# Graph attention on one Trainium2 core: each phase's first half is worked inside the turn of the phase before

## The chip, the cores and the metric

The kernel runs on one core of a Trainium2 chip, in one launch. The metric is the device time of the whole kernel in microseconds, of which a change touches one stage. The engines are named as the profile names them: PE is TensorE, DVE is VectorE, ACT is ScalarE, POOL is GpSimd and SP is SyncE.

## What is computed

Four graph layers follow each other over 3,125 nodes with 128 features, each with a residual and a layer norm. Only the last one is touched by the change. It is attention over 53,125 edges of the list plus one loop for each node, in four heads of 32 features:

```python
loop = jnp.arange(n, dtype=edge_index.dtype)
src = jnp.concatenate([edge_index[0], loop]); dst = jnp.concatenate([edge_index[1], loop])
h = (x @ W.T).reshape(n, heads, out_ch)
e = einsum('ehc,hc->eh', h[src], att[:, :out_ch]) + einsum('ehc,hc->eh', h[dst], att[:, out_ch:])
e = leaky_relu(e, 0.2)
alpha = exp(e - segment_max(e, dst)[dst])
alpha = alpha / maximum(segment_sum(alpha, dst)[dst], 1e-10)
out = segment_sum(h[src] * alpha[..., None], dst) + bias
x = layernorm(x + out)
```

Edges come sorted by dst, so the edges of one node are neighbours in the list.

## The kernel before

**Units and phases.** The edges are cut into 440 units of up to 128 edges (TU), each unit within one tile of 128 nodes. 32 units make a phase (GP), and there are 14 phases (PHASES), the last with 24 units. In a phase an edge's place in its unit is the partition, and four heads by 32 units are 128 columns.

**What a phase does.** The work of a phase has two halves. The first half makes the logits. DVE's `segments` (L1467 to L1483) makes flags from the sorted list: where a node's run begins and ends, and where a run goes on across units. `node_values` (L1485) makes one-hots of all 32 units in one instruction (L1487, `ohT`). PE's `spread` (L948 to L957, the matmuls are L956) multiplies them with the nodes' values in two lots of 16 units, each in two groups of 8 with a register load ahead, and DVE reduces each lot to `f8` (L1492). PE transposes the loop's logits (L994), which ACT keeps as `self_l` (L659). DVE adds the value that came with the gathered rows (L1535, after a wait for the gathers) and makes the leaky relu (L1536), PE transposes the result (L998) and DVE copies it (L1539). The second half is the softmax along the runs: two scans for the maximum (L1541, L1542), a row of unit ends through PE (`to_row`, L973), scans over it, a column back through PE (`to_col`, L976), ACT's exponentials (L664, L665), the same with sums (L1574 to L1596), a reciprocal (L1605), and the weights, which PE transposes (L1023, L1024) and ACT keeps as `ab_e` (L670).

**What follows a phase.** ACT weighs the gathered rows of each unit with four instructions, one for each head (`weigh`, L654). DVE makes a one-hot for each unit (`ones_for`, L1465). PE adds both products of a unit into the sums that stay in its banks (`node_sums`, L968 and L969). Weighted rows and one-hots each have a ring of 16 units (WR), so a unit's slot is free once the unit 16 before it is summed. POOL gathers the rows of the source nodes, one unit for each instruction (L492), into a ring of 96 units (GR), and waits there for the sum of the unit 96 before. After a phase, DVE scales one column of the sums that two phases share (L1612), and PE's first sums of the next phase but one wait for that (`rescaled`).

**What sets the order.** Every engine has one list, written by hand and worked in order. In turn p the engines do all of phase p, and between its steps they do the weighing and sums of phase p-1, in six groups of units (S_GROUPS, with 12, 5, 5, 4, 3 and 3 units). Every step of a phase that goes through PE uses the same bank, `scratch`: PE may write a step when the step before has been read (`scratch_free`, semaphore `scratch_read`), nine steps for each phase (STEPS). Seven times a phase DVE tells PE that an operand is there (READY, `operand_ready`).

## Time and profile before

| | us |
|---|---|
| median of 3 runs | 2579.05 |
| lowest and highest | 2577.96, 2579.22 |
| the profiled execution, its own time | 2575.72 |
| its span in the trace | 2573.9 |
| attention: first gather to last sum, in that span | 1760.6 to 2536 |

The span runs from the first to the last instruction. In a row of the timeline the columns are the start, the time (of all instructions that the row merges), engine, line, operation, what it writes and reads, how many, and in brackets how long the engine was idle before and what ended that. PEld is PE's loading of weights. In the answer by stretches each engine has its busy time and its number of instructions, then comes the granted clock of TensorE as a share of 2.4 GHz.

### The profile page before, as it was taken

The page shows a single profiled execution, that of the slowest core. Times are in us where ns is not written, and L with a number is a line of the kernel's source. Part 1 is how long each engine was busy: PE and PEld are TensorE (multiplying, and loading weights), DVE is VectorE, ACT ScalarE, POOL GpSimd, SP SyncE. Part 2 cuts the span into 40 slices and gives each one's busy share as a digit, 9 for nine tenths or more (in the row PEclk, how much of TensorE's full clock was granted, in tenths as well). Part 3 has the DMA queues.
Part 4 walks back from the last instruction along what each step waited for, and adds up shares of the span by engine and source line. Part 5 has one row for each costly group of instructions (what it writes and reads, how often), then busy time and mean ns, then how long its engine had stood idle before and what let it go on. Part 6 is the DMA issues. An engine that isn't in the chain of part 4 may idle for free.

```text
span 2573.9 us, 30846 instructions
## 1 busy us (share of the span) xinstructions
PE 1804.2 (70%) x6492; PEld 1197.8 (47%) x6492; DVE 1191.1 (46%) x4897; ACT 816.6 (32%) x2587; POOL 1281.9 (50%) x1347
## 2 busy tenths in 40 slices
PE   7677677666679989996666666652566776767774
PEld 3334444443344444443343334331465675656764
DVE  4299988885344333401111111133554455544455
ACT  4144334332232323340000000000444655446554
POOL 1277777777100000017777777724777765655200
PEclk9897777877789989985555555555555555555555
DMA  7133333332303132152212222113223222222000
GB/s 231 66 99 100 94 93 94 93 93 87 121 1 159 60 153 113 60 222 53 53 52 53 52 53 53 53 32 98 70 70 85 70 61 58 60 71 56 21 1 26
DMA packets 77229, 201.84 MB, mean 78 GB/s; under 512 B 28114, under 2 KB 38411, under 8 KB 73748
## 3 DMA queue, kind: packets, MB, share of 16 engines
q0 software_dynamic: 42528, 87.58, 13.6%
q1 hardware_dynamic: 24532, 89.77, 9.3%
q10 hardware_dynamic: 10016, 22.65, 2.4%
q8 instruction: 71, 1.16, 0.2%
q14 instruction: 82, 0.67, 0.1%
HBM read 149.41 MB, written 50.49 MB: 78 GB/s over the span
## 4 chain that ended last, share of the span: by engine, by line
PE 44%; DVE 25%; DMA 13%; issue 7%; POOL 7%; ACT 3%; DVEq 0%; SPq 0%; ACTq 0%; POOLq 0%
DMA big<-typed_table,code_cols 12%; PE PS L882 10%; PE PS L968 9%; POOL big L477 6%; DVE big L1225 5%; PE PS L789 4%; PE PS L721 3%; DVE big L1223 3%; DVE big L1224 3%; PE PS L969 3%; PE PS L956 2%; PE PS L782 2%; DVE big L1231 2%; PE PS L694 2%; ACT big L654 1%
## 5 line engine op out<-in xcount | busy, mean ns | idle before, releaser
L477 POOL DMA_INDIRECT big<-typed_table,code_cols x880 | 835.7, 950 | 851.3 <-DMA typed_table<-work 486.3
L789 PE MATMUL PS<-big 128*128 128x128 f32 x1760 | 544.1, 431 | 275.7 <-DMA big<-typed_table,code_cols 257.0
L789 PEld LDWEIGHTS PS<-big 128*128 128x128 f32 x1760 | 377.1, 280 | 449.9 <-issue 448.4
L492 POOL DMA_INDIRECT big<-gat_table,src_cols x440 | 436.7, 993 | 269.2 <-PE PS L969 105.1
L1231 DVE TENSOR_SCALAR big<-count_f,rel 128x128 f32<-128x128 f32 x880 | 186.9, 291 | 524.1 <-PE PS L789 524.1
L968 PE MATMUL PS<-big 128*128 128x128 f32 x880 | 340.3, 491 | 72.4 <-ACT big L654 68.5
L654 ACT ACTIVATE big<-big,xT 128x32 f32<-128x32 f32 x1760 | 375.3, 307 | 0.0
L968 PEld LDWEIGHTS PS<-big 128*128 128x128 f32 x880 | 236.5, 329 | 89.3 <-issue 89.1
L782 PE MATMUL PS<-big 128*128 128x416 bf16 x611 | 192.6, 431 | 109.3 <-DVE big L1225 71.6
L969 PEld LDWEIGHTS PS<-xT,big 128*128 128x128 f32 x880 | 240.4, 333 | 0.0
L1225 DVE TENSOR_SCALAR big<-count_h,hT 128x400 bf16<-128x400 f16 x611 | 222.7, 365 | 0.0
L543 ACT ACTIVATE big<-PS 128x416 uint16<-128x416 f32 x196 | 101.4, 517 | 316.2 <-PE PS L782 295.1
L969 PE MATMUL PS<-xT,big 128*128 128x4 f32 x880 | 188.0, 284 | 0.0
L636 ACT ACTIVATE buf<-PS,bcol 128x1536 f32<-128x1536 f32 x1 | 1.5, 1541 | 559.0 <-PE PS L789 559.0
L1223 DVE TENSOR_SCALAR big<-laneb,hT 128x128 bf16<-128x128 bf16 x611 | 155.6, 255 | 43.4 <-PE PS L782 43.1
L782 PEld LDWEIGHTS PS<-big 128*128 128x128 bf16 x611 | 67.1, 110 | 213.9 <-issue 178.7
L1224 DVE TENSOR_SCALAR big<-count_f,hT 128x16 bf16<-128x16 f32 x611 | 156.1, 255 | 0.0
L882 PE MATMUL PS<-big,rows 128*128 128x512 f32 (+1 forms) x350 | 144.1, 562 | 15.3 <-DVE big L1366 15.3
L956 PE MATMUL PS<-hT,buf 128*128 x440 | 66.0, 199 | 112.2 <-DVE buf L1487 76.4
L882 PE MATMUL PS<-big,xn 128*128 128x512 f32 (+1 forms) x350 | 140.1, 553 | 2.2 <-DVE big L1366 2.1
L610 ACT ACTIVATE big<-big 128x512 f32<-128x512 uint16 (+1 forms) x168 | 91.3, 571 | 102.4 <-PE PS L882 102.4
L1366 DVE CAST big<-big 128x512 f32<-128x512 uint16 (+1 forms) x182 | 67.1, 390 | 120.7 <-PE PS L882 120.5
(319 smaller groups left out, 1676.2 us busy)
## 6 DMA issues: line engine op xcount, KB each, us to landing
big<-counts SPq DMA_DIRECT2D x12, 3328.0 KB, 10.4
typed_table<-work SPq DMA_DIRECT2D x50, 512.0 KB, 2.6
counts<-big ACTq DMA_DIRECT2D x49, 416.0 KB
buf<-rel_rows SPq DMA_DIRECT2D x14, 1040.0 KB, 5.8
big<-typed_table,code_cols POOLq DMA_INDIRECT x880
big<-gat_table,src_cols POOLq DMA_INDIRECT x440
gat_table<-rows SPq DMA_DIRECT2D x5, 330.0 KB, 3.1
out_dram<-rows SPq DMA_DIRECT2D x4, 320.0 KB
```

What stands on the lines that cost most here:

```text
L477: pool.indirect_dma_start(g[:, u % SG, :], None, typed_table, bass.IndirectOffsetOnAxis(ap=code_cols[:, u:u + 1], axis=0)).then_inc(arrive ...
L492: pool.indirect_dma_start(gg[:, u % GR, :], None, gat_table, bass.IndirectOffsetOnAxis(ap=src_cols[:, u:u + 1], axis=0)).then_inc(arrived[ ...
L654: last = act.activation(wm[:, u % WR, here], gg[:, u % GR, here], ACT.Copy, scale=ab_e[:, GP * h + u % GP:GP * h + u % GP + 1])
L782: pe.matmul(PSB[:, ds(where, 1), SLOT_AT:SLOT_AT + CCOLS].rearrange("p a c -> p (a c)"), low_hot[:, v % AR, :], hot[:, v % AR, :], start=F ...
L789: pe.matmul(PS[:, ds(tile * P, P)], g[:, b, :], one[:, u % SR, :], start=False, stop=True, skip_group_check=True).then_inc(sum_done[k], 1)
L882: pe.matmul(bank(n % 2, w), table[:, s * P:(s + 1) * P], ct[:, t % CT, 0:w], start=(s == 0), stop=(s == SRC_TILES - 1)).then_inc(cast_used, 1)
L968: pe.matmul(PS[:, ds(tile * P, P)], wm[:, u % WR, :], one3[:, u % WR, :], start=False, stop=True, skip_group_check=True)
L969: pe.matmul(PS[:, ds(tile * HEADS + BETA_AT, HEADS)], one3[:, u % WR, :], by_head(ab_e[:, P:2 * P])[:, :, u % GP], start=False, stop=True, ...
L1223: dve.tensor_scalar(low_hot[:, v % AR, :], laneb[:, :], lo4[:, v:v + 1], None, ALU.is_equal)
L1224: dve.tensor_scalar(hot[:, v % AR, WCOLS:CCOLS], lane[:, 0:DEG], rel4[:, v:v + 1], None, ALU.is_equal)
L1225: dve.tensor_scalar(hot[:, v % AR, 0:WCOLS], count_h[:, :], key4[:, v:v + 1], None, ALU.is_equal).then_inc(hot_ready, 1)
L1231: dve.tensor_scalar(one[:, u % SR, :], lane, rel7[:, u:u + 1], None, ALU.is_equal).then_inc(one_ready[k], 1)
```

## The change

Names first: `step_of` and `operand_of` count the steps by name, since a turn's nine steps are now a mix of two phases (MIXED): those of turn p's own softmax, and `spread0`, `spread1`, `self` and `logits` of phase p+1. The turn of the last phase has the five softmax steps alone (BACK), and the four first steps of phase 0 stand ahead of the loop (FRONT).

- PE does the spreads, the transpose of the loop's logits and that of the logits for phase p+1 within turn p, between groups of sums of phase p-1. The registers of a lot's 16 units are loaded at once.
- DVE does the reduces, the added values and the leaky relu (`edge_logits`, with its wait for the gathers of phase p+1) and the copy of the logits for phase p+1 within turn p. At the end of turn p it makes the flags and the one-hots `ohT` of phase p+2. The flags on one partition (`row_flags`) are made in turn p itself.
- The tiles that live across turns have two buffers each, the second in `work`.
- The groups of sums are 4, 6, 6, 6, 5 and 5 units. DVE makes the one-hots of a phase's group 0 at the end of the turn before its sums.
- ACT does two groups of weights ahead of the exponentials, and the copy of the weights comes ahead of the last group.
- The scaling of the shared column is done a turn later, before the first sums of the next phase.

```diff
-S_GROUPS = (12, 5, 5, 4, 3, 3)
+FRONT = ("spread0", "spread1", "self", "logits")
+BACK = ("carry_top", "back_top", "carry_sum", "back_sum", "weights")
+MIXED = ("carry_top", "back_top", "spread0", "spread1", "carry_sum", "self", "back_sum", "logits", "weights")
+S_GROUPS = (4, 6, 6, 6, 5, 5)
 assert TU % 8 == 0 and WUP % AN == 0 and PAD_DST // WIN == WINS - 1 and 4 * TURN == GP * PHASES and sum(S_GROUPS) == GP
+
+
+def step_of(p, name, skipped=()):
...
+        same, reset = ([take(P + 2) for take in (vee, extra)] for _ in range(2))
+        in_first, in_last, off_first, off_last, final, logit, self_l = ([take(P) for take in (vee, extra)] for _ in range(7))
+        f8, ab_e = ([take(2 * P) for take in (vee, extra)] for _ in range(2))
+        cur = vee(P)
...
+            keep_self(0)
             for p in range(PHASES):
-                act.wait_ge(scratch_ready, STEPS * p + 3)
-                act.activation(self_l, scratch(0, P), ACT.Copy).then_inc(scratch_read, 1)
-                if p > 0:
-                    for q in range(3):
-                        weigh(group_units(p - 1, q))
+                weigh(p - 1, 0)
+                weigh(p - 1, 1)
                 act.wait_ge(exp_in, p + 1)
                 act.activation(ew, ew, ACT.Exp)
                 act.activation(few_e, few[:, 0:12], ACT.Exp).then_inc(exp_done, 1)
-                if p > 0:
-                    for q in range(3, 6):
-                        weigh(group_units(p - 1, q))
-                act.wait_ge(scratch_ready, STEPS * p + 9)
-                act.activation(ab_e, scratch(0, 2 * P), ACT.Copy).then_inc(scratch_read, 1)
-                act.wait_ge(scratch_read, STEPS * p + 9)
-            weigh(phase_units(PHASES - 1))
+                weigh(p - 1, 2)
+                if p + 1 < PHASES:
+                    keep_self(p + 1)
+                weigh(p - 1, 3)
+                weigh(p - 1, 4)
+                act.wait_ge(scratch_ready, step_of(p, "weights"))
+                act.activation(ab_e[p % 2], scratch(0, 2 * P), ACT.Copy).then_inc(scratch_read, 1)
+                weigh(p - 1, 5)
+                act.wait_ge(scratch_read, step_of(p, "weights"))
+            for q in range(6):
+                weigh(PHASES - 1, q)
...
+            def spread(p, name, units):
+                scratch_free(p, name)
+                pe.load(regs[0:len(units)], tile7[0:1, units[0]:units[0] + len(units)])
...
+                if q == 0 and p > 0:
+                    pe.wait_ge(rescaled, p)
...
+            pe.wait_ge(banks_zero, 2)
+            spreads(0)
+            turn_self(0)
+            turn_logits(0)
+            for p in range(PHASES):
+                more = p + 1 < PHASES
+                pe.wait_ge(operand_ready, operand_of(p, "carry_top"))
+                scratch_free(p, "carry_top")
                 to_row(0, top_f[:, P - 1:P])
                 to_row(P, top_b[:, 0:1]).then_inc(scratch_ready, 1)
-                sums_between(2)
-                pe.wait_ge(operand_ready, ready + 4)
-                scratch_free()
+                node_sums(p - 1, 0)
+                pe.wait_ge(operand_ready, operand_of(p, "back_top"))
+                scratch_free(p, "back_top")
                 to_col(0, m_out[:, 0:P])
                 to_col(1, m_out[:, P:2 * P]).then_inc(scratch_ready, 1)
-                sums_between(3)
-                pe.wait_ge(operand_ready, ready + 5)
-                scratch_free()
+                node_sums(p - 1, 1)
+                if more:
+                    spreads(p + 1)
+                node_sums(p - 1, 2)
+                pe.wait_ge(operand_ready, operand_of(p, "carry_sum"))
+                scratch_free(p, "carry_sum")
                 to_row(0, sum_f[:, P - 1:P])
                 to_row(P, sum_b[:, 0:1]).then_inc(scratch_ready, 1)
-                sums_between(4)
-                pe.wait_ge(operand_ready, ready + 6)
-                scratch_free()
+                if more:
+                    turn_self(p + 1)
+                node_sums(p - 1, 3)
+                pe.wait_ge(operand_ready, operand_of(p, "back_sum"))
+                scratch_free(p, "back_sum")
                 to_col(0, s_out[:, 0:P])
                 to_col(1, s_out[:, P:2 * P])
                 to_col(2, s_out[:, 2 * P:3 * P]).then_inc(scratch_ready, 1)
-                sums_between(5)
-                pe.wait_ge(operand_ready, ready + 7)
-                scratch_free()
+                if more:
+                    turn_logits(p + 1)
+                node_sums(p - 1, 4)
+                pe.wait_ge(operand_ready, operand_of(p, "weights"))
+                scratch_free(p, "weights")
                 pe.transpose(scratch(0, P), ab[:, 0:P], identf[:, :])
                 pe.transpose(scratch(P, P), ab[:, P:2 * P], identf[:, :]).then_inc(scratch_ready, 1)
-            pe.wait_ge(rescaled, PHASES - 1)
-            pe.wait_ge(scratch_read, STEPS * PHASES)
-            for u in range(GP * (PHASES - 1), TU, 8):
-                node_sums(range(u, u + 8))
+                node_sums(p - 1, 5)
+            pe.wait_ge(scratch_read, step_of(PHASES - 1, "weights"))
+            for q in range(6):
+                node_sums(PHASES - 1, q)
...
+                dve.wait_ge(rel_in[k], 16 * (p // 2 + 1))
+                dve.tensor_scalar(ohT, rel_all[k][:, :, 0:P], pcol[:, 0:1], None, ALU.is_equal).then_inc(hotT_ready, 1)
+
+            def row_flags(p):
...
+            def edge_logits(p):
+                nu = len(phase_units(p))
+                dve.wait_ge(arrived[p % 3], 16 * (2 * len(range(p % 3, TU, SG)) + GP * (p // 3) + nu))
+                dve.wait_ge(operand_ready, operand_of(p, "self"))
+                s0 = GP * (p % 3)
+                link(dve.tensor_tensor(by_head(pre)[:, :, 0:nu], gg[:, s0:s0 + nu, FEAT:TROW].rearrange("p u h -> p h u"),
+                                       by_head(f8[p % 2][:, 0:P])[:, :, 0:nu], ALU.add))
+                dve.scalar_tensor_tensor(out=cur, in0=pre, scalar=0.2, in1=pre, op0=ALU.mult, op1=ALU.max).then_inc(operand_ready, 1)
+
+            def keep_logits(p):
+                dve.wait_ge(scratch_ready, step_of(p, "logits"))
+                dve.tensor_copy(logit[p % 2], scratch(0, P)).then_inc(scratch_read, 1)
+
+            def rescale(p):
+                if p > 0:
+                    col = dve.value_load(first_col[0:1, p:p + 1], min_val=0, max_val=PADN - 1)
+                    dve.wait_ge(sums3, GP * p)
+                    dve.tensor_scalar(PS[:, ds(col, 1)], PS[:, ds(col, 1)], back_s[:, 2:3], None, ALU.mult).then_inc(rescaled, 1)
...
+            segments(0)
+            keep_spread(0, 0, 16)
+            keep_spread(0, 1, 16)
+            node_values(0)
+            edge_logits(0)
+            keep_logits(0)
+            segments(1)
...
+                dve.wait_ge(scratch_read, step_of(p, "logits"))
+                dve.tensor_tensor_scan(top_f, reset[k][:, 0:P], logit[k], -LOW, ALU.add, ALU.max)
+                dve.tensor_tensor_scan(top_b[:, ::-1], reset[k][:, P:0:-1], logit[k][:, ::-1], -LOW, ALU.add, ALU.max).then_inc(operand_ready, 1)
+                row_flags(p)
...
+                ones_for(p - 1, 2)
+                if more:
+                    keep_spread(p + 1, 0, 16)
+                    keep_spread(p + 1, 1, min(16, len(phase_units(p + 1)) - 16))
...
+                if more:
+                    node_values(p + 1)
+                ones_for(p - 1, 3)
...
+                ones_for(p - 1, 4)
+                if more:
+                    edge_logits(p + 1)
...
+                if more:
+                    keep_logits(p + 1)
+                dve.scalar_tensor_tensor(out=ab[:, P:2 * P], in0=ab[:, P:2 * P], scalar=-1.0, in1=final[k], op0=ALU.add, op1=ALU.mult).then_inc(operand_ready, 1)
+                ones_for(p - 1, 5)
+                ones_for(p, 0)
+                if p + 2 < PHASES:
+                    segments(p + 2)
+                if p == PHASES // 2:
+                    here = xn[:, :].rearrange("p (t d) -> p t d", d=FEAT)
...
+            rescale(PHASES - 1)
+            for q in range(1, 6):
+                ones_for(PHASES - 1, q)
...
```

Left out are the bodies of `step_of` and `operand_of`, which look a step's number up in the lists above, the indices `[k]` with k = p % 2 on the doubled tiles, and `keep_spread`, which holds the reduce of L1492.

On DVE, at the head of a phase before (L1481 to L1483 flags, L1487 the one-hots of 32 units, L1492 the reduces, L1465 the one-hots for sums, L1535 and L1536 the logits):

```order
L1483 TENSOR_SCALAR low_link<-hT 1x33
L1487 TENSOR_SCALAR buf<-buf,pcol 128x4096
L1492 TENSOR_REDUCE xT<-PS 128x8x16 x2
L1495 TENSOR_TENSOR xT<-xT,hT 128x128
L1465 TENSOR_SCALAR big<-count_f,rel 128x128 x12
L1535 TENSOR_TENSOR xT<-big,xT 128x128
L1536 SCALAR_TENSOR_TENSOR xT<-xT 128x128
```

And on DVE at the end of a turn now (L1669 the last instruction of the weights, L1506 the one-hots for sums, L1511 to L1518 the flags, L1520 the one-hots of 32 units, L1592 and L1593 the first scans of the next turn):

```order
L1669 SCALAR_TENSOR_TENSOR xT<-xT 128x128
L1506 TENSOR_SCALAR big<-count_f,rel 128x128 x9
L1511 TENSOR_TENSOR xT<-hT 128x128
L1512 TENSOR_SCALAR xT<-xT 128x129
L1513 SCALAR_TENSOR_TENSOR xT<-xT,onesf 128x127
L1514 SCALAR_TENSOR_TENSOR xT<-xT,onesf 128x127
L1515 TENSOR_SCALAR xT<-xT 128x128
L1516 TENSOR_SCALAR xT<-xT 128x128
L1517 TENSOR_SCALAR xT<-xT 128x128
L1518 SCALAR_TENSOR_TENSOR xT<-hT,xT 128x128
L1520 TENSOR_SCALAR buf<-buf,pcol 128x4096
L1592 SCALAR_TENSOR_TENSOR xT<-work 128x128
```

The reduces and the logits no longer stand behind the one-hots: between the one-hots of 32 units and the first scan of a turn there is nothing any more.

On ACT, one turn before (L659 `self_l`, L654 the weighing with four instructions for each unit, L664 and L665 the exponentials, L670 `ab_e`):

```order
L659 ACTIVATE xT<-PS 128x128
L654 ACTIVATE big<-big,xT 128x32 x88
L664 ACTIVATE xT<-xT 128x256
L665 ACTIVATE few_e<-few 1x12
L654 ACTIVATE big<-big,xT 128x32 x40
L670 ACTIVATE xT<-PS 128x256
```

And one turn of ACT now (L677 the weighing, L690 and L691 the exponentials, L683 `self_l` of the next phase, L698 `ab_e`; `work` holds the second buffers):

```order
L677 ACTIVATE big<-big,xT 128x32 x40
L690 ACTIVATE xT<-xT 128x256
L691 ACTIVATE few_e<-few 1x12
L677 ACTIVATE big<-big,xT 128x32 x24
L683 ACTIVATE xT<-PS 128x128
L677 ACTIVATE big<-big,xT 128x32 x44
L698 ACTIVATE work<-PS 128x256
L677 ACTIVATE big<-big,xT 128x32 x20
```

The copy of the weights now stands ahead of the last 5 of the 32 units, and `self_l` ahead of 16 of them.

On PE, the end of a turn and the head of the next before (L969 the last sum, L1023 and L1024 the weights, L954 the register load and L956 the matmuls of a spread):

```order
L969 MATMUL PS<-xT,big 128x4
L1023 MATMUL PS<-identf,xT 128x128
L1024 MATMUL PS<-identf,xT 128x128
L954 TENSOR_LOAD wraw
L955 ISA
L956 MATMUL PS<-hT,buf 128x24
```

And the place of the first spread on PE now (L1000 the last sum of group 1, L979 the register load and L982 the matmuls of the spread):

```order
L999 MATMUL PS<-big 128x128
L1000 ISA
L1000 MATMUL PS<-xT,big 128x4
L979 TENSOR_LOAD wraw
L981 ISA
L982 MATMUL PS<-hT,buf 128x24
```

The spread moved from behind the weights' transposes to between two groups of sums.

## Rows read from the trace of the kernel before

**Rows 1.** The page: busy time of each engine, and the granted clock in 40 slices.

```profile
PE 1804.2 (70%) x6492; PEld 1197.8 (47%) x6492; DVE 1191.1 (46%) x4897; ACT 816.6 (32%) x2587; POOL 1281.9 (50%) x1347
...
PEclk9897777877789989985555555555555555555555
```

**Rows 2.** The chain that ended last (start, us): the reciprocal of phases 0, 1, 13.

```profile
1818.64 0.96 DVE xT L1605
...
1871.49 0.96 DVE xT L1605
...
2511.40 0.96 DVE xT L1605
```

**Rows 3.** The waits from 1900 to 2400 us: total, times, longest.

```profile
ACT xT L659 <- PE PS L994: 120.5, 9, 13.7
...
DVE xT L1492 <- PE PS L956: 69.2, 18, 3.9
```

**Rows 4.** The timeline of PE, from 1927 to 1988 us.

```profile
1932.07 1.23 PE L956 MATMUL PS<-hT,buf 128*128 x8 [4.77 <-DVE buf L1487]
1933.90 1.21 PE L956 MATMUL PS<-hT,buf 128*128 x8 [0.60 <-issue]
1936.51 1.19 PE L956 MATMUL PS<-hT,buf 128*128 x8 [1.40 <-DVE xT L1492]
...
1940.46 0.48 PE L994 MATMUL PS<-identf,xT 128*128 128x128 f32 x1 [0.98 <-DVE xT L1495]
...
1957.70 1.01 PE L973 MATMUL PS<-identf,xT 128*1 128x128 f32 x4
1958.64 0.80 PE L968 MATMUL PS<-big 128*128 128x128 f32 x2
...
1963.00 1.01 PE L976 MATMUL PS<-onesf,m_out 1*128 1x1 f32 x4
1967.11 0.79 PE L968 MATMUL PS<-big 128*128 128x128 f32 x2 [3.11 <-ACT big L654]
...
1975.28 1.43 PE L976 MATMUL PS<-onesf,s_out 1*128 1x1 f32 x6 [1.00 <-DVE s_out L1596]
1976.64 0.80 PE L968 MATMUL PS<-big 128*128 128x128 f32 x2
```

**Rows 5.** The timeline of ACT, from 1927 to 1988 us.

```profile
1941.21 18.73 ACT L654 ACTIVATE big<-big,xT 128x32 f32<-128x32 f32 x88
...
1966.03 8.57 ACT L654 ACTIVATE big<-big,xT 128x32 f32<-128x32 f32 x40
1980.57 0.38 ACT L670 ACTIVATE xT<-PS 128x256 f32<-128x256 f32 x1 [5.97 <-PE PS L1024]
```

**Rows 6.** The timeline of DVE, from 1800 to 1860 and from 1927 to 1988 us.

```profile
1844.89 0.39 DVE L1535 TENSOR_TENSOR xT<-big,xT 128x128 f32<-128x128 f32 x1 [9.01 <-DMA big<-gat_table,src_cols]
...
1976.75 0.16 DVE L1600 COPY back_s<-PS 128x3 f32<-128x3 f32 x1 [1.52 <-PE PS L976]
...
1979.49 0.29 DVE L1608 SCALAR_TENSOR_TENSOR xT<-xT 128x128 f32<-128x128 f32 x1
...
1980.51 0.29 DVE L1469 TENSOR_TENSOR xT<-hT 128x128 f32<-128x128 bf16 x1
...
1983.21 1.27 DVE L1487 TENSOR_SCALAR buf<-buf,pcol 128x4096 bf16<-128x4096 bf16 x1
```

**Rows 7.** Stretches: the gathers of L492 alone, then all engines in 20 us of sums.

```profile
1760.00:2080.00 320.00, 244.47 (x247) 0.50 0.30 78
...
2160.00:2180.00 20.00, 20.00 (x95) 19.36 (x95) 7.02 (x32) 12.90 (x61) 14.79 (x16) 0.50 0.21 49
```

**Rows 8.** The timeline of POOL: the gather beside the one-hots of 32 units.

```profile
1929.67 2.41 POOL L492 DMA_INDIRECT big<-gat_table,src_cols  x1 [0.30 <-issue]
```

**Rows 9.** The groups by line and shape: the bias added to all nodes, once.

```profile
L1529 DVE TENSOR_TENSOR xn<-xn,L3b_bc 128x3200 f32<-128x3200 f32 x1 | 3.5, 3483 | 0.0
```

**Rows 10.** The timeline of PE: the first sum of the last phase.

```profile
2515.81 0.79 PE L968 MATMUL PS<-big 128*128 128x128 f32 x2 [1.86 <-DVE big L1465]
```

More of the change, by code:

```diff
@@ L645, in _, with weigh @@
             relational(GROUPS, last=True)
-            def weigh(units):
-                for u in units:
+            def weigh(p, q):
+                if p < 0:
+                    return
+                for u in group_units(p, q):
                     if u >= WR:
@@ L968, in node_sums @@
                     pe.matmul(PS[:, ds(tile * P, P)], wm[:, u % WR, :], one3[:, u % WR, :], start=False, stop=True, skip_group_check=True)
-                    pe.matmul(PS[:, ds(tile * HEADS + BETA_AT, HEADS)], one3[:, u % WR, :], by_head(ab_e[:, P:2 * P])[:, :, u % GP],
+                    pe.matmul(PS[:, ds(tile * HEADS + BETA_AT, HEADS)], one3[:, u % WR, :], by_head(ab_e[p % 2][:, P:2 * P])[:, :, u % GP],
                               start=False, stop=True, skip_group_check=True).then_inc(sums3, 1)
@@ L976, in to_col, with spreads @@
                 return pe.matmul(scratch(at, 1), row, onesf[0:1, 0:1], start=True, stop=True)
-            pe.wait_ge(banks_zero, 2)
-            for p in range(PHASES):
-                ready = READY * p
-                def sums_between(q):
-                    if p > 0:
-                        if q == 0 and p > 1:
-                            pe.wait_ge(rescaled, p - 1)
-                        node_sums(group_units(p - 1, q))
+            def spreads(p):
                 pe.wait_ge(hotT_ready, p + 1)
@@ L989, in _ @@
                 units = phase_units(p)
-                spread(p, 0, units[0:16])
-                spread(p, 0, units[16:])
-                pe.wait_ge(operand_ready, ready + 1)
-                scratch_free()
-                pe.transpose(scratch(0, P), f8[:, P:2 * P], identf[:, :]).then_inc(scratch_ready, 1)
-                sums_between(0)
-                pe.wait_ge(operand_ready, ready + 2)
-                scratch_free()
-                pe.transpose(scratch(0, P), cur, identf[:, :]).then_inc(scratch_ready, 1)
@@ L999, in _, with turn_self, turn_logits @@
-                sums_between(1)
-                pe.wait_ge(operand_ready, ready + 3)
-                scratch_free()
+                spread(p, "spread0", units[0:16])
+                spread(p, "spread1", units[16:])
+            def turn_self(p):
+                pe.wait_ge(operand_ready, operand_of(p, "self"))
+                scratch_free(p, "self")
+                pe.transpose(scratch(0, P), f8[p % 2][:, P:2 * P], identf[:, :]).then_inc(scratch_ready, 1)
+            def turn_logits(p):
+                pe.wait_ge(operand_ready, operand_of(p, "logits"))
+                scratch_free(p, "logits")
+                pe.transpose(scratch(0, P), cur, identf[:, :]).then_inc(scratch_ready, 1)
```

183 lines of the change are left out of this document (80 added, 103 removed).

## The prediction

> **What bounds the kernel now.** I read the page first. No engine is full over the span (PE is busy for 70% of it), and TensorE's granted clock is 0.5 in the second half [rows 1]. So I read the stage that changes, attention. The chain that ended last passes the same instruction, the reciprocal L1605, once a phase: at 1818.64, 1871.49 and, in phase 13, 2511.40 us [rows 2]. From phase 1 to phase 13 that is 639.9 us in 12 steps, so **a phase lasts 53.3 us**. Within one, PE has 32 units of sums at 0.85 us: five units and the handover behind them take 4.36 us, from 1958.64 to 1963.00 [rows 4], and I take 0.853 for a unit, 27.3 us for 32. ACT has as much: 88 instructions in 18.73 us are 0.851 us a unit [rows 5]. POOL gathers 247 units in 319.4 us from its first at 1760.6, or 1.293 us a unit and **41.4 us for 32** [rows 7]. All three need less than 53.3, because the first half of a phase stands between the weights of one phase and the sums that follow them: over nine phases ACT waited 120.5 us for the transpose of the loop's logits, 13.4 us each time, and DVE 69.2 us for the spreads, 7.7 us each time [rows 3]. The critical wait is that serial front.
>
> **What the change does to a turn.** It adds no work. The spreads, both transposes, the reduces and the logits of phase p+1 go between groups of sums of phase p-1. I lay out PE's list of a turn, as starts from the first `to_row`, and look at each step for whether PE or another comes last.
>
> - The first `to_row` and the register load behind it: 0.94 us when loads are hidden (1957.70 to 1958.64 [rows 4]), 1.05 here.
> - 4 units 3.41, `to_col` 0.95, 6 units 5.12: the first spread starts at 10.5. DVE must have read the step before, and has: from `to_row` it has scans, 6 one-hots and seven small instructions, about 6.5 us.
> - The two spreads. 16 matmuls take 2.43 (8 in 1.23 and 8 more in 1.21) [rows 4]. Between the lots lie DVE's reduce and the load of registers, 0.60 + 0.81: the first lot's last matmul ends at 1935.11, and the next starts at 1936.51 after an idle 1.40 [rows 4]. The pause of 0.60 within a lot, for the second load [rows 4], goes, but I leave 0.60 for the load ahead of the sums that follow. 2.43 + 1.40 + 2.43 + 0.60 = 6.86.
> - 6 units 5.12, so `to_row` for the sums starts at 22.5. The transpose of the loop's logits must wait until DVE has read that row: 1.60 in all.
> - The next six units wait for ACT, which has done its 16 units by then and waits for this copy. From the transpose to the weighing is 0.75 (1940.46 [rows 4] to 1941.21 [rows 5]), from the weighing to the first sum 1.08 (1966.03 [rows 5] to 1967.11 [rows 4]): 1.83.
> - 6 units 5.12. `to_col` with three columns and DVE's read of it: 1.70 until the logits' transpose (1.47 from 1975.28 to DVE's start at 1976.75 [rows 4, 6], its 0.16 and a handover). That transpose and an unhidden load, 0.90.
> - 5 units 4.27. The weights' transposes: DVE's end at 1979.78 to ACT's start at 1980.57 [rows 5, 6] is 0.79, ACT's copy 0.28, and 1.08 to the first sum: 2.10 from PE's start. ACT's last group now stands behind this copy, so PE waits here.
> - 5 units 4.27.
>
> The sum is 1.05 + 3.41 + 0.95 + 5.12 + 6.86 + 5.12 + 1.60 + 1.83 + 5.12 + 1.70 + 0.90 + 4.27 + 2.10 + 4.27 = **44.3 us a turn**.
>
> **Whether another engine comes last.** DVE's weights take 3.03 from its read of the column (1976.75 to 1979.78 [rows 6]) and 0.3 for the copy of the logits put into it; PE has 0.22 + 0.90 + 4.27 = 5.4 in that time, so DVE is 2.0 early. From the weights to the next turn's `to_row` DVE has 9 one-hots (1.85), the flags and one-hots of phase p+2, 3.2 (1980.51 to 1984.48 less 0.75 of flags on one partition, which stay in the turn [rows 6]) and two scans (0.8): 5.9. PE has 2.10 + 4.27 = 6.4. So DVE is covered, by 2.5 us with both. In one turn it also adds the bias to all nodes, 3.48 us [rows 9], which costs 1.0. ACT's 32 units are 27.2 and its copies and exponentials about 1.5; its waits are those counted above. POOL's 41.4 is under 44.3, with 2.9 to spare. The register load, the unit's pace and the handovers are the costs of which the trace shows the kind but not the place. Nearest rows: a load costs nothing when hidden (behind `to_row`, 0.94) and 0.60 when not. Three more unhidden loads, and 0.3 at each of three handovers, would make 47.0; the loads that I count all hidden would give 42.9, and below 41.4 POOL holds it. The second buffers lie in another tile of the same memory and the same shape, so I cost them at nothing; hidden by DVE's 2.0 us, they would have to lengthen some ten instructions by 0.2 each to be seen.
>
> **The fill and the end.** Here the new order loses. In turn 0 there are no sums to cover the front of phase 1, and DVE's wait for the gathers of phase 1 now stands ahead of the weights of phase 0. Those gathers landed at 1844.89 (before, DVE had waited 9.01 us for them) [rows 6]. So the weights of phase 0 are ready at 1844.9 + 0.7 for the logits + 3.35 = 1849.0, against some 1820.5 before (1818.64 [rows 2] and three instructions): **28.5 us lost**. Turn 1's `to_row` is at 1849.0 + 0.8 + 3.2 + 0.8 = 1853.8. Phase 2's gathers (the 96th issued at 1760.6 + 96 x 1.293 = 1884.7, landed 1.5 later) hold turn 1 up by 0.5; phase 3's come just in time, later ones early. Then 12 turns at 44.3, 531.6, plus 0.5 and 1.0: turn 13's `to_row` is at 2386.9. That turn has no front of a next phase: 1.05 + 3.41 + 0.95 + 5.12 + 5.12 + 0.94 + 5.12 + 1.4 + 4.25 + 2.1 + 4.27 = 33.7, and 0.8 for the scaling of the shared column, which now stands ahead of the last phase's sums. These start at 2386.9 + 34.5 = 2421.4. Before, they started at 2515.81 [rows 10]. What follows (24 units, the norm, the output) is unchanged. **The gain is 94.4 us**: 2575.72 for the profiled execution becomes 2481.3. The median of the runs is 3.3 above that execution, so I forecast **2485** for it.
>
> **Row against rule.** In 20 us of nothing but sums PE was busy for 20.00, at a granted clock of 0.50, that is 1.2 GHz [rows 7]. So sums without a gap don't raise the clock here, and I keep all of PE's times. The Trainium skill, "TensorE: Matmul & The Clock Gate", section "Why this matters for your kernels", says that keeping TensorE busy takes it to full rate. By that rule a turn with fewer gaps would run at 2.4 GHz; the trace speaks against it.
>
> **Rivals.**
> - *TensorE's granted clock rises* to 1.0 in the denser turns. For it: the page has stretches at 1.0 in the first half [rows 1]. Against it: the 20 us above. PE's 27.3 of sums would halve, ACT's 27.2 would not, and POOL would be the bound at 41.4: 12 x 2.9 = 35 less, 2450. The same time comes if the handovers cost less than I think. Chance 0.12.
> - *The handovers through the one scratch bank cost more.* PE stands at four of them for a new reason (between the two lots, ahead of the loop's logits, ahead of the logits, ahead of the last group). At 1 us more each a turn is 48.3, which gives 2485 + 12 x 4 = 2533. For it: all four wait for another engine's read. Against it: each has its like in the rows, which I used. Chance 0.14.
> - *Slower: the gathers.* The gather that ran beside the one-hots of 32 units took 2.41 us [rows 8] where the mean of 247 is 0.99 [rows 7], 1.42 more. DVE's work is now squeezed from 53 into 44 us, and DVE waits for gathers with the weights of the turn queued behind that wait, and with them ACT and PE. The new kernel is slower if a turn is over 44.3 + 94.4 / 12 = 52.2, so if POOL needs 1.63 us a unit. That is 7.6 more slowed gathers in a turn (10.8 over 41.4, by 1.42). With eight, 52.8 a turn, it gives 2485 + 12 x 8.5 = 2587. The Trainium skill, "GPSIMD Engine Reference", section "Specifications", says that GpSimd's memory interface is shared with VectorE and contended by instructions with two inputs in SBUF. Against it: DVE runs such instructions all through the phase, and 247 gathers still took 1.293 each. Chance 0.03.
> - *The overlap does not come about*, since one bank in strict order makes each step of the front wait for a step of the softmax: a turn stays at 50 to 53, and with the fill lost the time is 2553 to 2589. Chance 0.04.
>
> **The numbers.** The forecast has a chance of 0.67, the rivals 0.12, 0.14, 0.03 and 0.04. The predicted time is 2485. The range reaches down to POOL's bound, 2450, and up to a turn of 47.2, 2520; outside lie most of the second rival and the two last. Some 0.2% is what a measurement can tell from no change. Faster by more than that: 0.93; within it: 0.02 (part of the last rival); slower: 0.05.
>
> **What would show it.** In the profile after, the reciprocal of DVE should come every 44.3 us (42 to 47). PE's busy share from turn 2 to 12 should be about 0.85, its clock still 0.5. The weights of phase 0 should be ready near 1849, with DVE waiting some 20 us for the gathers in turn 0 and hardly later. ACT's longest wait in a turn should be for the loop's logits, near 10 us, and PE's longest the two for ACT, some 1 to 1.5 us each. I am wrong if PE waits for DVE at the head of a turn, if POOL runs without a wait to its last gather, or if the clock leaves 0.5.

## The result, and the profile after

The changed kernel takes **2492.65 us** (median of 4 runs, 2490.55 to 2496.38), the kernel before 2578.51 on the same chip (4 runs, 2577.33 to 2579.22): a ratio of 0.967, 95% interval 0.965 to 0.969. The forecast was 2485. The profiled execution took 2496.38, with a span of 2494.5.

The page of the changed kernel: busy time, then PE's busy share and granted clock in 40 slices.

```profile
PE 1797.5 (72%) x6492; PEld 1193.1 (48%) x6492; DVE 1187.8 (48%) x4900; ACT 816.3 (33%) x2587; POOL 1276.2 (51%) x1347
...
PE   7777776766679989997666666664237888887884
...
PEclk9888678788589999987555555555555555555555
```

Busy times are those of [rows 1] within 7 us: no work was added. PE's slices of the pipelined turns (from 1852 to 2390 us) show a 7 or an 8, and the clock stays at 0.5, that is 1.2 GHz.

DVE's timeline: the reciprocal of phases 0, 1, 12 and 13, which answers to [rows 2], and ahead of it the wait of turn 0 for gathers.

```profile
1848.84 0.38 DVE L1547 TENSOR_TENSOR xT<-big,work 128x128 f32<-128x128 f32 x1 [18.32 <-DMA big<-gat_table,src_cols]
...
1850.69 0.95 DVE L1664 RECIPROCAL xT<-xT 128x128 f32<-128x128 f32 x1
...
1891.78 0.95 DVE L1664 RECIPROCAL xT<-xT 128x128 f32<-128x128 f32 x1
...
2389.54 0.95 DVE L1664 RECIPROCAL xT<-xT 128x128 f32<-128x128 f32 x1
...
2425.70 0.95 DVE L1664 RECIPROCAL xT<-xT 128x128 f32<-128x128 f32 x1
```

From phase 1 to 12 are 497.76 us in 11 turns: **45.25 us a turn** on average (45.33 in most, one of 46.2 with the bias, one of 43.6), where a phase took 53.3 before.

PE's timeline, one turn (4 units of sums are one group, so each step runs from one row to the next).

```profile
1993.79 1.01 PE L1004 MATMUL PS<-identf,xT 128*1 128x128 f32 x4
1994.85 0.79 PE L999 MATMUL PS<-big 128*128 128x128 f32 x2
...
1998.35 1.01 PE L1007 MATMUL PS<-onesf,m_out 1*128 1x1 f32 x4
1999.29 0.80 PE L999 MATMUL PS<-big 128*128 128x128 f32 x2
...
2004.44 0.85 PE L982 MATMUL PS<-hT,buf 128*128 x16
2007.21 2.36 PE L982 MATMUL PS<-hT,buf 128*128 x16 [1.93 <-issue]
2011.13 0.79 PE L999 MATMUL PS<-big 128*128 128x128 f32 x2 [1.56 <-issue]
...
2016.34 1.01 PE L1004 MATMUL PS<-identf,xT 128*1 128x128 f32 x4
2018.08 0.45 PE L1018 MATMUL PS<-identf,work 128*128 128x128 f32 x1 [0.73 <-DVE L2W_sb L1573]
2019.82 0.79 PE L999 MATMUL PS<-big 128*128 128x128 f32 x2 [1.29 <-ACT big L677]
...
2025.03 1.44 PE L1007 MATMUL PS<-onesf,s_out 1*128 1x1 f32 x6
2026.81 0.45 PE L1023 MATMUL PS<-identf,xT 128*128 128x128 f32 x1 [0.34 <-DVE back_s L1659]
2028.41 0.79 PE L999 MATMUL PS<-big 128*128 128x128 f32 x2 [1.16 <-ACT big L677]
...
2032.70 0.45 PE L1061 MATMUL PS<-identf,xT 128*128 128x128 f32 x1
...
2034.76 0.79 PE L999 MATMUL PS<-big 128*128 128x128 f32 x2 [1.40 <-ACT big L677]
```

The front's steps stand between sums, and no idle time is over 2 us, where [rows 4] had 4.77 and 3.11. The releaser in brackets must be read with care: behind some that say ACT, DVE or issue, a register load turns out below to have come last. PE's sequencer has rows of its own for these loads, called PEldq TENSOR_LOAD, with their durations; they are shown where a reading rests on them.

The waits from 1900 to 2400 us (total, times, longest) that answer to [rows 3].

```profile
ACT work L683 <- PE PS L1018: 68.3, 6, 11.7
ACT xT L683 <- PE PS L1018: 58.1, 5, 11.7
...
PE PS L999 <- ACT big L677: 42.4, 33, 1.4
...
PE PS L982 <- issue: 19.2, 10, 1.9
PE PS L999 <- issue: 15.6, 10, 1.6
```

ACT still waits some 11.5 us a turn (126.4 in 11; the two rows are the two buffers) for the loop's logits, but with its units done; PE's own waits are three of at most 1.4 us a turn for what the profile calls ACT (33 in 11 turns), and two on issue.

The first sums of the last phase, which answer to [rows 10], and the gathers, with shortest, median and longest duration in ns.

```profile
2436.41 0.79 PE L999 MATMUL PS<-big 128*128 128x128 f32 x2 [1.27 <-DVE big L1506]
```

```profile
L513 POOL DMA_INDIRECT big<-gat_table,src_cols x440: 939/944/3793, 1766.4 to 2349.1; - x147
```

From the first gather to the last phase's first sum are 2436.41 - 1766.4 = 670.0 us, where they were 2515.81 - 1760.6 = 755.2. So **the attention stage gained 85.2 us**, all but what the medians differ by (85.9). The first gather came 5.8 us later in this execution, though the change doesn't touch the stages ahead of it: in the kernels below, which leave those stages alone too, it comes between 1761.1 and 1767.9 us.

### The profile page after: what moved, and what is told of

Read it like the earlier page. It is cut to its first block, busy times and chain, and to the rows that moved or that the text cites. A ratio compares the mean times of both kernels' runs of the same rounds, so it can differ in the third digit from the quotient of the medians.

```text
span 2494.5 us, 30835 instructions
## 1 busy us (share of the span) xinstructions
PE 1797.5 (72%) x6492; PEld 1193.1 (48%) x6492; DVE 1187.8 (48%) x4900; ACT 816.3 (33%) x2587; POOL 1276.2 (51%) x1347
## 3 DMA queue, kind: packets, MB, share of 16 engines
q0 software_dynamic: 42528, 87.58, 14.6%
## 4 chain that ended last, share of the span: by engine, by line
PE 44%; DVE 21%; DMA 13%; POOL 8%; issue 7%; ACT 7%; SPq 0%; DVEq 0%; ACTq 0%; POOLq 0%
DMA big<-typed_table,code_cols 12%; PE PS L912 10%; PE PS L999 9%; POOL big L498 5%; DVE big L1263 5%; PE PS L819 5%; ACT big L677 5%; PE PS L751 4%; DVE big L1261 3%; DVE big L1262 3%; PE PS L1000 3%; POOL big L513 2%; PE PS L812 2%; DVE big L1269 2%; PE PS L724 2%
## 5 line engine op out<-in xcount | busy, mean ns | idle before, releaser
L513 POOL DMA_INDIRECT big<-gat_table,src_cols x440 | 429.5, 976 | 216.7 <-issue 102.7
L677 ACT ACTIVATE big<-big,xT 128x32 f32<-128x32 f32 x896 | 192.4, 307 | 0.0
L677 ACT ACTIVATE big<-big,work 128x32 f32<-128x32 f32 x864 | 185.4, 308 | 0.0
L1000 PEld LDWEIGHTS PS<-xT,big 128*128 128x128 f32 x448 | 122.4, 333 | 0.0
L1000 PEld LDWEIGHTS PS<-work,big 128*128 128x128 f32 x432 | 118.0, 333 | 0.0
```

Source lines behind the costliest of these rows:

```text
L513: pool.indirect_dma_start(gg[:, u % GR, :], None, gat_table, bass.IndirectOffsetOnAxis(ap=src_cols[:, u:u + 1], axis=0)).then_inc(arrived[ ...
L677: last = act.activation(wm[:, u % WR, here], gg[:, u % GR, here], ACT.Copy, scale=ab_e[p % 2][:, GP * h + u % GP:GP * h + u % GP + 1])
L1000: pe.matmul(PS[:, ds(tile * HEADS + BETA_AT, HEADS)], one3[:, u % WR, :], by_head(ab_e[p % 2][:, P:2 * P])[:, :, u % GP], start=False, sto ...
```

## The experiments

The first theory is that PE's list paces the turn, and that it is 1 us longer than forecast because register loads stand behind a wait or a transpose. Its rivals: ACT's weighing (the name in PE's brackets), DVE, or the gathers hold it. Each kernel is the changed one with one edit, all timed in 5 rounds beside the kernel before (2578.0, 2578.0 and 2579.9 on the three chips). The changed kernel itself, again, took 2492.56 (ratio 0.9672, 0.9658 to 0.9685); "less" and "more" below are against that.

> The changed kernel once more, on the chip that the next three share, as what they are compared with. Both theories: 2490 to 2497 us, a turn of 45.3 us.

**1. The load ahead of the logits' transpose.**

```diff
+                load_group(p - 1, 4)
                 if more:
                     turn_logits(p + 1)
-                node_sums(p - 1, 4)
+                node_sums(p - 1, 4, loaded=True)
```

> PE loads the registers of group 4 ahead of its wait for the logits' transpose, where it is idle anyway. Theory 1 (PE paces the turn, and loads behind a wait stand on its path): of the 1.60 us from that transpose to the next sum some 0.25 stays, a turn is 44.0 us, the time falls by 11 x 1.3 = 14 to 15 us. Theory 2 (those 1.60 us are ACT's weights, as the profile names ACT): no change, 45.3 us a turn. Theory 3 (gathers or DVE pace the turn): the 1.3 us come back as a wait elsewhere, no change.

2478.18, 14.4 less (ratio 0.9614, 0.9601 to 0.9627). PE's timeline of this kernel:

```profile
2022.92 0.45 PE L1029 MATMUL PS<-identf,xT 128*128 128x128 f32 x1 [0.34 <-DVE back_s L1666]
2023.22 0.79 PE L1005 MATMUL PS<-big 128*128 128x128 f32 x2
```

And the load itself in the changed kernel, on PE's sequencer (shortest, median and longest duration in ns, here of one):

```profile
L994 PEldq TENSOR_LOAD <-wraw x1: 1246/1246/1246, 2026.8 to 2026.8; - x1
```

The step is 0.30 us instead of 1.60, and 12 times 1.30 is 15.6 (the turn in which DVE also adds the bias gained only 0.2). ACT's order was not touched, and the wait said to be for ACT is gone. So it was the load, which alone takes 1.25.

**2. The load ahead of the wait for the bank, in the spreads.**

```diff
-                scratch_free(p, name)
                 pe.load(regs[0:len(units)], tile7[0:1, units[0]:units[0] + len(units)])
+                scratch_free(p, name)
```

> In each spread PE loads its 16 registers ahead of the wait for the bank, so beside DVE's reduce of the lot before. Theory 1: the idle time between the two lots falls from 1.93 us to the 0.6 of the reduce and a handover, 0.7, a turn is 44.1 us and the time falls by 13 to 14 us. Theory 3: no change.

2482.25, 10.3 less (0.9635, 0.9622 to 0.9648), so less than I expected. PE's timeline of this kernel:

```profile
1998.83 2.36 PE L982 MATMUL PS<-hT,buf 128*128 x16 [1.10 <-DVE work L1534]
2002.75 0.79 PE L999 MATMUL PS<-big 128*128 128x128 f32 x2 [1.56 <-issue]
```

The idle time between the lots fell from 1.93 to 1.10, not 0.7. What is left is named as DVE's reduce, but that ends at 1998.32, and the load, which now begins once the first lot is issued (1997.55) and takes 1.10, ends at 1998.65. So moving the load hid 0.83 of it, and it still comes last.

**3. ACT's last group ahead of its copy of the weights.**

```diff
+                weigh(p - 1, 5)
                 act.wait_ge(scratch_ready, step_of(p, "weights"))
                 act.activation(ab_e[p % 2], scratch(0, 2 * P), ACT.Copy).then_inc(scratch_read, 1)
-                weigh(p - 1, 5)
```

> ACT weighs the last group ahead of the copy of the weights, as before the change, since it stands idle for 5.25 us there. Theory 1: PE's idle 1.40 us behind the weights' transposes goes but for some 0.2 to 0.3 of a load, a turn is 44.2 us and the time falls by 11 x 1.1 = 12 to 15 us. ACT is then early at the head of the next turn too, which should be worth nothing, since DVE's maximum ends the wait there. Theory 3: no change.

2467.44, 25.1 less (0.9573, 0.956 to 0.9586), twice what I expected. PE's timeline of this kernel, behind the weights' transposes:

```profile
2023.70 0.45 PE L1061 MATMUL PS<-identf,xT 128*128 128x128 f32 x1
...
2024.16 0.64 PE L999 MATMUL PS<-big 128*128 128x128 f32 x2
```

From the first transpose to the sum is 0.46 us, where it was 2.06. Here the name ACT was right. I had thought that an unhidden load would take its place; it stayed hidden. With 0.15 less in the group that follows, 0.26 between the lots and 0.09 at the logits the turn is 2.1 shorter, and 12 times that is 25.2. ACT now waits 2.48 us for DVE ahead of its exponentials instead, in time that was free.

**4. `self_l` behind group 3.**

```diff
+                weigh(p - 1, 3)
                 if p + 1 < PHASES:
                     keep_self(p + 1)
-                weigh(p - 1, 3)
```

> ACT weighs group 3 ahead of its copy of the loop's logits, for which it stands idle 11.6 us. The profile puts PE's idle 1.29 us ahead of group 3 down to ACT. Theory 1a (it is ACT's weights): those 1.29 us go, 15 us less, a turn of 44.0. Theory 1b (PE's own register load behind the transpose ends at nearly the same time, as behind the logits' transpose, where ACT had long been done and 1.51 to 1.60 us still passed): from the transpose to the sum falls only from 1.74 to 1.5 or 1.6, 2 to 3 us less in all.

2484.8, 7.8 less (0.9635, 0.9622 to 0.9649), neither of the two. The step behind the self transpose, PE's timeline:

```profile
2013.03 0.45 PE L1018 MATMUL PS<-identf,work 128*128 128x128 f32 x1 [0.73 <-DVE L2W_sb L1573]
2014.12 0.79 PE L999 MATMUL PS<-big 128*128 128x128 f32 x2 [0.64 <-issue]
```

It is 1.09, was 1.74. So both held it: ACT's weights came last by 0.65, and a load (0.82 from behind the transpose's issue) lay under them, which still leaves PE idle for 0.64. An edit that removes one shows only the difference.

**5. More work for DVE at the end of the turn:** 6 or 20 more comparisons of 128x128 ahead of the flags.

```diff
-                    segments(p + 2)
+                    segments(p + 2, 6)
```

> Six more instructions of 0.33 us on DVE at the end of each turn (a tile that nobody reads), 2.0 us. DVE ends the scans 3.5 us ahead of PE's first step of the next turn. Theory 1 (DVE's end of a turn is covered): no change, within 3 us. Rival (what DVE does at a turn's end is on the path): 24 us more.

> Twenty such instructions, 6.6 us on DVE in each of 12 turns. Theory 1: 3.5 of them are covered, 3.1 are not, 12 x 3.1 = 37 us more, a turn of 48.4. Rival (nothing is covered): 79 us more.

With 6: 2494.66, 2.1 more (0.9676, 0.9663 to 0.9689), which is inside the interval. With 20: 2543.77, **51 more** (0.9869, 0.9854 to 0.9884). PE's timeline with 20:

```profile
2005.33 1.01 PE L1004 MATMUL PS<-identf,xT 128*1 128x128 f32 x4 [2.75 <-DVE xT L1595]
2007.73 0.79 PE L999 MATMUL PS<-big 128*128 128x128 f32 x2 [1.38 <-ACT big L677]
```

DVE's scaling of the shared column, for which the first sums of a turn wait, in the changed kernel and then with 20:

```profile
1994.00 0.23 DVE L1559 TENSOR_SCALAR PS<-PS,back_s  x1 [2.73 <-PE PS L1000]
```

```profile
2006.88 0.23 DVE L1561 TENSOR_SCALAR PS<-PS,back_s  x1 [0.58 <-issue]
```

DVE has room in the turn for the new work, and for 6 more, but not for 20. Past the edge the price has two parts: PE waits 2.75 for the scans ahead of `to_row`, and its step from there to the first sum is 2.40 where it was 1.06. The profile puts the second down to ACT, but ACT had weighed that unit by 2002.2. DVE reaches the scaling only behind the scans and the flags on one partition: it ends at 2007.11 here and ended at 1994.23 in the changed kernel, and both times the first sum comes 0.62 later, with a load of 0.34 between them. So the second part is a wait for DVE too. Together they are 4.1 a turn; 0.27 less between the lots leaves some 3.9 (49.25 against 45.33), and the time from phase 0 to phase 1 is 5.6 longer: together the 51. My expectation took 3.5 for DVE's spare time, the lead of its scans. Its spare time is the wait ahead of the scaling, 2.73, of which 0.58 stays even with 20: some 2.1, which covers the 2.0 of 6 instructions, where the 20 took 6.54.

**6. Flags and one-hots one ahead**, behind the one-hots of group 1, and not at the turn's end.

```diff
                 ones_for(p - 1, 1)
+                if more:
+                    segments(p + 1)
...
-                if p + 2 < PHASES:
-                    segments(p + 2)
```

> Flags and one-hots of phase p+1 are made one ahead, within turn p behind the one-hots of group 1, not two ahead at a turn's end. The 3.2 us move on DVE from a stretch with 3.5 us to spare to one where DVE waits for the spreads: its operand for the exponentials comes 3.2 us later, ACT waits 3.4 us more for it, and no weight of group 2 is wanted before both spreads are done. Theory 1: no change, within 4 us. Rival (making them two ahead at the turn's end is what pays): 12 x 3.2 = 38 us more.

2510.59, 18.0 more (0.9738, 0.9725 to 0.9752), between the two. DVE's timeline of this kernel, then PE's:

```profile
2002.45 0.16 DVE L1618 COPY back_m<-PS 128x2 f32<-128x2 f32 x1
```

```profile
2004.06 2.45 PE L982 MATMUL PS<-hT,buf 128*128 x16
2008.42 2.36 PE L982 MATMUL PS<-hT,buf 128*128 x16 [1.92 <-issue]
```

PE's array doesn't wait for DVE anywhere new. But the first lot takes 2.45 instead of 0.85, and the second comes 4.36 behind it instead of 2.77. The lot may be issued once DVE has read `back_m`. In the changed kernel that is at 1999.94, 4.5 us before its turn, and the 16 matmuls stand in the queue by then. Here it is at 2002.61. The load (1.12) and its handovers bring the first matmul to 2004.06, and at 2.45 for 16 issues the lot ends at 2006.51. A turn is 46.95. So against this place **the turn's end, two ahead, is worth 18 us**, through issue and not through data.

**7. All four, then registers of their own.** The first kernel has edits 1 to 4. The second also puts group 2 into 6 registers of its own, loaded ahead of the spreads, and loads group 3 ahead of the self transpose:

```diff
+                load_group(p - 1, 2, early)
                 if more:
                     spreads(p + 1)
-                node_sums(p - 1, 2)
+                node_sums(p - 1, 2, loaded=True, into=early)
...
+                load_group(p - 1, 3)
                 if more:
                     turn_self(p + 1)
-                node_sums(p - 1, 3)
+                node_sums(p - 1, 3, loaded=True)
```

> The four edits together: group 4's registers loaded ahead of the logits' transpose, a lot's registers ahead of the wait for the bank, ACT's last group ahead of the copy of the weights, its group 3 ahead of the loop's logits. By the turns measured one by one PE's list would be 45.3 - 1.3 - 0.9 - 2.1 - 0.6 = 40.4 us. Theory 1: that is a shade under POOL's 32 gathers (1.275 us each, 40.8), so a turn is 40.8 to 41.4 and the time 2438 to 2446. Rival (the four gains overlap, since a wait that goes uncovers the next): a turn of 42.5, 2458.

> As c1_all, and group 2's registers are its own and loaded ahead of the spreads, group 3's ahead of the transpose of the loop's logits. PE's list would be 1.3 and 0.6 shorter, 38.5 us. Theory 1 (POOL is the bound from here): nothing more to gain, within 4 us of c1_all, and POOL works from its first gather to its last with hardly a wait. Rival (PE still paces): 22 us under c1_all.

2446.95 (0.9483, 0.947 to 0.9496), a turn of 41.15, 1 us above the expected range; and **2440.73** (2439.73 to 2443.4; 0.9464, 0.9451 to 0.9477), a turn of 40.97, where I had expected it within 4 us of the first. The second beats both kernels of this case. Against the first, PE's steps are 1.54 shorter behind the spreads (3.92 to 2.38) and 0.85 behind the self transpose (1.09 to 0.24), but 1.33 longer from the first lot to the second (1.34 to 2.67), as that lot is no longer queued ahead, and 0.87 longer ahead of the logits' transpose (2.06 to 2.93): together 0.19. The difference of the two medians, 6.2, is more than 12 times that. Their intervals overlap, though all five times of the second lie under all five of the first (2444.07 to 2449.07); in the profiled executions the 11 turns differ by 3.3, and where the rest comes from is not shown. The last wait, in the second kernel, on DVE and then on PE:

```profile
2048.96 0.38 DVE L1558 TENSOR_TENSOR xT<-big,xT 128x128 f32<-128x128 f32 x1 [3.54 <-DMA big<-gat_table,src_cols]
```

```profile
2046.97 1.44 PE L1015 MATMUL PS<-onesf,s_out 1*128 1x1 f32 x6
2049.89 0.45 PE L1031 MATMUL PS<-identf,xT 128*128 128x128 f32 x1 [1.49 <-DVE back_s L1670]
```

and its waits from 1900 to 2300 us:

```profile
DVE xT L1558 <- DMA big<-gat_table,src_cols: 34.8, 10, 3.6
...
POOL big L513 <- PE PS L1008: 32.3, 106, 0.3
```

DVE waits for gathers in every turn, and POOL for nobody over 0.3 us. The gathers have become a bound, which the half of them tests. They are not the only wait left: from the first `to_row` to the first sum this kernel takes 1.89, and the first of the two as well, where the changed kernel took 1.06. DVE has no spare time left there, as with the 20 instructions of (5).

**8. Half of the gathers.** Every second gather of attention is left out, and with it the rows that those units add up; all else is issued. Once on the changed kernel, once on the last one.

```diff
-            for u in range(TU):
+            for u in range(0, TU, 2):
```

> The changed kernel, in which every second unit of the attention's gathers is left out, with the waits for them counted to match. It tells what the wait for gathers costs at the fill, and whether POOL has a part in the turns. Theory 1 (it has none once the first turns are over): the waits of 25.1 us for phase 0 and 18.3 for phase 1 shrink to some 4 and 0, 38 us less, and a turn stays at 45.3. Rival (gathers also slow the turns): more than 38 us less, and shorter turns.

> c2_own_registers with every second unit of the attention's gathers left out, as in d1_half_gathers. If POOL bounds c2_own_registers, this shows PE's list as it is without it. Theory 1: a turn of 38.5 us, the time some 38 + 12 x 2.5 = 68 us under c2_own_registers. Rival (POOL was not the bound): 38 us under it.

On the changed kernel 2455.01, 37.6 less (0.9516, 0.9503 to 0.9529; the kernel before was 1.9 us slower on this chip than on that of the comparison, so up to 39.5), with the turn of 45.3 unchanged. The reciprocal of phase 0 stands 47.1 us behind the first gather (1814.65, the gather at 1767.54), where it was 84.3: 37.2 less. So the gathers cost the changed kernel the fill and nothing after it. On the last kernel 2388.93, 51.8 less: the reciprocal of phase 0 comes 45.0 us after the first gather, not 84.4, which is 39.4, and the turn goes from 40.97 to 39.75, 12 times 1.22 or 14.6. The two make 54, 2 more than the medians differ by. So the gathers hold that kernel's turn, by 1.2 us: the step from `to_col` to the logits' transpose is 1.78 again instead of 2.93. I had expected 38.5. Two steps of the turn say why it is 39.75. Between the lots are 2.70, where the first kernel of (7) had 1.34. And the head of the turn waits for DVE, whatever the name in the brackets; DVE's scaling and PE's first step of this kernel:

```profile
2056.76 0.23 DVE L1570 TENSOR_SCALAR PS<-PS,back_s  x1 [0.59 <-issue]
```

```profile
2055.82 1.01 PE L1012 MATMUL PS<-identf,xT 128*1 128x128 f32 x4
2057.62 0.79 PE L1007 MATMUL PS<-big 128*128 128x128 f32 x2 [0.79 <-ACT big L677]
```

That step is 1.80 instead of 1.06, and the sum again comes 0.63 behind the scaling. So with half of the gathers 0.74 us of a turn is a wait for DVE, and not PE's own work. That the scaling could come ahead of the flags on one partition was not tried.

## Why the prediction was right, and where it missed

**What bounds the turn: right, and shown.** PE's list paces it. Every edit that shortened a step of that list came out within 1.2 us of 12 times its step (1 to 4), the gathers don't matter at 45.3 (8), and neither do 6 more instructions on DVE (5). The gain of 94.4 was 85.9.

**The turn, 44.3: 45.33.** Step by step, forecast and measured: first `to_row` 1.05, 1.06; 4 units 3.41, 3.50; `to_col` 0.95, 0.94; 6 units 5.12, 5.15; spreads 6.86, 6.69; 6 units 5.12, 5.21; to the self transpose 1.60, 1.74; to group 3 1.83, 1.74; 6 units 5.12, 5.21; to the logits' transpose 1.70, 1.78; **to group 4 0.90, 1.60**; 5 units 4.27, 4.29; weights to group 5 2.10, 2.06; 5 units 4.27, 4.36. The term that was mis-sized is "that transpose and an unhidden load, 0.90": 0.70 of the 1.03. I took the load's price from the pauses of 0.60 in [rows 4] and gave it to every load. The loads in the two kernels, on PE's sequencer: before, those of 8 registers; after, those of a lot's 16; after, that of group 2's 6.

```profile
L954 PEldq TENSOR_LOAD <-wraw x6: 589/594/597, 1931.3 to 1986.3; - x6
```

```profile
L979 PEldq TENSOR_LOAD <-wraw x18: 1101/1106/1117, 1910.9 to 2278.8; - x18
```

```profile
L994 PEldq TENSOR_LOAD <-wraw x1: 1480/1480/1480, 2009.4 to 2009.4; - x1
```

So the pause before was the whole load of 8 registers, and 0.60 is not the price of every load: group 4's 5 registers take 1.25, all of it open (1). The trace before held that too, with 1.24 to 1.26 for the 5 registers from unit 17 of a phase. Another 0.4 are the handovers behind the groups, up to 0.09 each, which I had read ([rows 4], 4.36 for five units) and left out of the groups' terms; the other steps cancel but for 0.1.

**The spreads: a sum right within 0.17 by luck.** From the first lot to the second I had 3.83, and it was 2.77: the 16 matmuls queued ahead ran in 0.85 and not 2.43, which gave back 1.58, but the pause was 1.93 and not 1.40, since 16 registers take 1.11 to load and I had left the load at its old size. From the second lot to the sums I had 3.03, and it was 3.92, since the load there takes 1.48 and not 0.60.

**DVE and POOL.** DVE was to be covered by 2.5 us at the turn's end; its scans ended at 1990.26, 3.5 before PE's `to_row` at 1993.79. The scaling of the shared column behind them, for which the first sums wait, is not in that sum; with it some 2.1 were to spare (5). The bias cost 0.9 (46.2 against 45.3; forecast 1.0). POOL was to have 2.9 us to spare at 1.293 a gather; it ran at 1.275 (251 in 320 us), and its bound of some 41 is where the last kernels ended (7), with DVE close behind (8).

**The fill: right within 2.1 us.** The weights of phase 0 were ready 86.3 us after the first gather (1852.69), forecast 88.4; DVE waited 18.3 for gathers, forecast some 20. That these gathers are the fill's price is shown by (8).

**The sum.** To the last phase's first sum I had 660.8 us from the first gather, and it was 670.0. Over 11 turns the miss was 9.5 (497.8 against 488.3, with the bias); the fill gave back 2.1; some 2 more lie in the first and last turns. That turn 12 is shorter by 1.7, as phase 13 has 24 units and a smaller spread, I had left out.

**The clock.** Sums without a gap had stayed at 0.50 [rows 7], and the denser turns did so too, with PE busy for 325 of 400 us (0.81, forecast about 0.85):

```profile
1900.00:2300.00 400.00, 325.35 (x1612) 296.30 (x1611) 225.77 (x908) 250.91 (x1173) 293.79 (x301) 0.50 0.30 76
```

The Trainium skill, "TensorE: Matmul & The Clock Gate", section "Why this matters for your kernels", says that keeping TensorE busy takes it to full rate. These turns do not agree with it: the granted clock was 0.50 over these 400 us. By that rule the time would have been near 2450, as the prediction estimated.

**The gathers were not slowed in the mean.** It was 976 ns over 440 (993 before), with DVE's work in 45 us instead of 53. Of those that ran beside the one-hots of 32 units 13 took 1.2 to 1.7 us, where before some took 2.41 [rows 8]. The longest, on DVE and POOL in turn 7:

```profile
2170.74 3.48 DVE L1676 TENSOR_TENSOR xn<-xn,L3b_bc 128x3200 f32<-128x3200 f32 x1
```

```profile
2171.24 3.79 POOL L513 DMA_INDIRECT big<-gat_table,src_cols  x1 [0.31 <-issue]
```

A gather issued beside the long addition with two inputs took 3.79 instead of 0.94. The Trainium skill, "GPSIMD Engine Reference", section "Specifications", says that GpSimd shares its SBUF interfaces with VectorE, with contention by VectorE's instructions that have two SBUF inputs. This gather agrees, a single case; next to the hundreds of such instructions of 0.3 us the median stayed at 0.944.

## What to carry to other kernels

When phases are overlapped on one in-order engine, list its steps and price every wait with what stands behind it in the queue: a register load or a run of short matmuls costs nothing while the queue is ahead, and its full length once a wait stops it. So put loads ahead of waits, and let other engines finish what a wait asks for well before it matters, not just in time. Measure an engine's spare time at the last thing that others wait for, not at the first. And price the next bound before polishing: of the 54 us that half of the gathers cost the last kernel, 39 are in the fill, which only an earlier or shorter set of gathers ahead of the first weights would shrink (not tried).

## What was unexpected of the hardware

- **A register load costs by where its list begins.** A turn has 32 units, and a load takes the numbers of the next few from one list. From a unit at a multiple of 4, in the two kernels of this case, 4 registers took 0.34 us, 5 took 0.59, 6 took 0.83, 8 took 0.59, 12 took 0.85 and 16 took 1.11. From units 10, 17, 22, 26, 27 and 29 they took some 0.25 us each: 3 took 0.76, 4 took 1.01, 5 took 1.25 and 6 took 1.48. It is the same in every turn to within 0.03 us. No run moves a group and changes nothing else, so this is a pattern and not shown as the cause; if it is, groups that begin at multiples of 4 would make the three loads of over 1.2 us short (not tried).
- **It costs nothing ahead of a wait.** Moved there, the load of 1.25 left a step of 0.30 instead of 1.60.
- **16 matmuls of a spread took 0.85 us or 2.36 to 2.45**, 0.05 or 0.15 each, with the same operands, by whether they were queued before the array got to them.
- **A releaser in the profile can be wrong where something else stands between.** "ACT big L677" stood at three waits of a turn: at one it was right (3), at one half right (4), and at one ACT had weighed the unit 3.7 us before the sum and the load was all of it (1). At the head of a turn the same name stood where DVE's scaling had come last (5, 8).
